# Column halves for all plain products but layer 0's projections, with other engine orders

### Which function is being tuned?

```python
# per batch row b (8 of them): x is 256 x 128, fp32
xn = layernorm(x)                                   # L0
q, k, v = xn @ query_mat, xn @ key_mat, xn @ value_mat      # 16 heads of 64
w = softmax(where(causal, q @ k.T * 64**0.5, -inf))
x = x + (w @ v).reshape(256, 1024) @ linear_m1 \
      + xn @ (ternary(weight) * alpha).T + bias
xn = layernorm(x)                                   # L1
q, k, v = [(xn @ w.T).reshape(16, 256, 64) for w in (wq, wk, wv)]   # no causal mask
q, k = apply_rope(q), apply_rope(k)
attn = (softmax(q @ k.T / 8) @ v).reshape(256, 1024) @ wo.T
# top-1 router: 8 experts, capacity 32 tokens each
disp, gate = route(xn, Wg)
moe = combine(gelu(dispatch(xn, disp) @ W1) @ W2, disp, gate)       # W1 128x512, W2 512x128 each
return x + attn + moe
```

### Which lines change?

`product` issues two matmuls, one for each half of the columns of the stationary operand, into the two halves of the partitions of the bank, and waits for what each half needs just ahead of it. Layer 0's Q, K and V and the small product `thr` use a new `whole`, which is `product` as it was. All four order tables are replaced, and with them the banks of the TensorE tasks.

```diff
--- before.py
+++ after.py
@@ -43,35 +43,36 @@
 
 
 PE_ORDER = """
-    xT0@01 Q.0@2 K.1@3 K.0@4 Q.1@5 S.2@67 S.3@10 S.0@23 K.2@4 thr@5 Q.2@6 Q.3@7 K.3@1 V.0.1@5 S.1@62 T.2@74 S.4@13 V.1.0@5 V.0.0@0
-    V.1.1@6 T.0@52 S.5@07 T.1@43 PV.0@2 PV.2@5 PV.1@6 T.4@31 T.3@42 out0.0@5 T.5@60 PV.4@7 PV.3@3 xT1.0@24 PV.5@1 k.0.1@5 k.0.0@6
-    out0.1@0 q.0.1@7 q.0.0@3 v.0.1@2 tk.0@41 xT1.1@56 v.0.0@0 logit@7 k.1.1@2 tq.0@56 k.1.0@3 place@4 q.1.1@1 v.1.0@0 v.1.1@5 tk.1@62
-    S.8@31 S.6@70 dT@65 xe@2 S.7@45 hid.0@3 q.1.0@1 T.8@62 hid.1@7 T.6@05 S.9@14 PV.8@6 PV.6@2 tq.1@05 hT@36 T.7@72 S.13@54 S.10@03
-    eo@6 T.9@71 S.11@42 S.12@06 PV.7@3 PV.9@1 T.13@57 T.10@23 out1.0@6 PV.10@1 T.12@03 T.11@42 PV.13@1 PV.12@7 PV.11@5 comb@3 out1.1@0
+    xT0@01 K.0@2 Q.0@3 K.1@4 K.2@5 Q.1@6 S.2@71 S.0@02 Q.2@3 thr@4 K.3@5 Q.3@6 V.1.1@7 S.1@43 V.1.0@2 V.0.0@5 V.0.1@6 T.2@70 S.3@14
+    T.0@52 S.5@37 T.1@60 PV.2@2 PV.0@4 PV.1@5 S.4@16 T.3@02 out0.0@4 T.5@53 PV.3@7 PV.5@2 xT1.0@01 T.4@64 q.0.1@3 k.0.0@5 PV.4@7
+    k.0.1@2 out0.1@0 v.0.0@1 q.0.0@6 tk.0@43 xT1.1@75 v.0.1@2 logit@0 v.1.1@1 q.1.0@5 place@7 k.1.1@6 k.1.0@3 xe@2 dT@10 tq.0@74
+    hid.0@2 hid.1@5 q.1.1@1 v.1.0@0 S.7@74 tk.1@36 S.9@10 hT@25 S.6@36 tq.1@42 eo@5 T.7@17 S.8@23 S.10@64 S.12@75 T.6@10 PV.7@2 comb@3
+    S.13@26 T.8@14 PV.6@0 PV.8@7 T.10@41 S.11@20 T.9@76 PV.10@1 T.13@45 T.12@60 PV.9@7 PV.13@5 T.11@21 PV.12@4 PV.11@3 out1.0@7
+    out1.1@0
 """
 
 ACT_ORDER = """
-    sq0 xTc0.0 Qc.0 Kc.1 Kc.0 Qc.1 exp.2.0 exp.2.1 exp.3.0 exp.0.0 Qc.3 Kc.2 exp.0.1 Vc.0.1 exp.3.1 exp.1.0 exp.1.1 tc.2.0 exp.4.1
-    tc.0.0 Vc.1.1 exp.4.0 oc.0 oc.2 exp.5.0 exp.5.1 tc.3.1 tc.3.0 tc.4.1 tc.5.1 tc.5.0 oc.4 oc.3 xTc1.0.1 vc.0.1 xTc1.1.1 xTc1.1.0
-    kc.0.0 vc.0.0 rexp qc.0.1 qc.0.0 vc.1.0 vc.1.1 kc.1.0 kc.1.1 exp.8.0 exp.8.1 xec exp.6.1 exp.6.0 exp.7.1 exp.7.0 gelu.0 gelu.1
-    exp.9.1 qc.1.0 hTc.1 exp.9.0 tc.7.1 exp.13.0 exp.10.0 exp.10.1 tc.9.1 exp.13.1 tc.9.0 exp.11.0 exp.12.1 exp.12.0 exp.11.1 tc.10.0
-    tc.13.1 tc.12.1 tc.11.1 tc.11.0 oc.12
+    sq0 xTc0.0 Kc.1 Kc.2 Qc.1 exp.2.0 Qc.2 exp.0.1 Qc.3 exp.0.0 exp.2.1 exp.1.0 exp.1.1 Vc.0.1 tc.2.1 tc.0.1 exp.3.1 exp.3.0 tc.1.1
+    oc.2 oc.0 exp.5.0 exp.5.1 tc.3.1 exp.4.1 exp.4.0 tc.5.0 oc.3 oc.5 xTc1.0.0 tc.4.0 tc.4.1 oc.4 vc.0.0 xTc1.1.1 xTc1.1.0 vc.0.1 rexp
+    vc.1.1 xec dTc.0 qc.0.0 qc.0.1 gelu.0 gelu.1 kc.1.0 exp.7.1 hTc.0 exp.7.0 exp.9.0 exp.6.0 exp.6.1 tc.7.0 tc.7.1 exp.9.1 exp.8.0
+    exp.8.1 exp.10.0 exp.10.1 exp.12.0 tc.8.1 exp.13.0 oc.6 exp.13.1 tc.10.1 exp.12.1 tc.9.1 exp.11.1 exp.11.0 tc.13.0 tc.12.1 tc.12.0
+    oc.13 tc.11.0 oc.12 oc.11
 """
 
 DVE_ORDER = """
-    ln0 xn.0 xTc0.1 max.2.0 max.2.1 thr0 max.3.0 rec.2.0 max.0.0 thr1 Qc.2 rec.2.1 rec.3.0 max.0.1 Kc.3 rec.0.0 max.3.1 rec.0.1
-    max.1.0 max.1.1 rec.3.1 max.4.1 rec.1.0 Vc.1.0 Vc.0.0 rec.1.1 tc.2.1 tc.0.1 rec.4.1 max.4.0 tc.1.1 tc.1.0 rec.4.0 max.5.0 max.5.1
-    oc.1 rec.5.0 tc.4.0 rec.5.1 x1.0 xn.1 xTc1.0.0 oc.5 rope.0.0.1 rope.0.0.0 x1.1 rope.1.0.1 xn.2 rope.1.0.0 kc.0.1 r0 r1 rope.0.1.1
-    rope.0.1.0 rope.1.1.1 r2 r3 max.8.0 max.8.1 dTc.0 max.6.1 rec.8.0 dTc.1 rec.8.1 max.6.0 max.7.0 rec.6.1 max.7.1 rec.6.0 rope.1.1.0
-    tc.8.0 tc.8.1 tc.6.0 rec.7.1 rec.7.0 tc.6.1 max.9.1 oc.8 max.9.0 oc.6 qc.1.1 rec.9.1 hTc.0 tc.7.0 max.13.0 rec.9.0 max.10.0
-    max.10.1 rec.13.0 max.13.1 rec.10.0 ys rec.10.1 max.11.0 rec.13.1 max.12.1 max.12.0 rec.11.0 oc.7 max.11.1 rec.12.1 oc.9 tc.10.1
-    rec.12.0 rec.11.1 oc.10 tc.13.0 tc.12.0 oc.13 oc.11 moe y.0 y.1
+    ln0 xn.0 xTc0.1 Kc.0 Qc.0 max.2.0 thr0 max.0.1 rec.2.0 thr1 max.0.0 Kc.3 rec.0.1 max.2.1 Vc.1.1 max.1.0 rec.0.0 rec.2.1 max.1.1
+    Vc.0.0 rec.1.0 Vc.1.0 tc.2.0 rec.1.1 max.3.1 max.3.0 tc.0.0 tc.1.0 rec.3.1 max.5.0 rec.3.0 max.5.1 oc.1 rec.5.0 max.4.1 rec.5.1
+    max.4.0 tc.3.0 rec.4.1 x1.0 rec.4.0 tc.5.1 xn.1 xTc1.0.1 rope.1.0.1 rope.0.0.0 rope.0.0.1 x1.1 xn.2 rope.1.0.0 kc.0.1 r0 r1 r2 r3
+    kc.0.0 rope.1.1.0 dTc.1 rope.0.1.0 rope.0.1.1 rope.1.1.1 vc.1.0 max.7.1 kc.1.1 max.7.0 max.9.0 rec.7.1 hTc.1 max.6.0 rec.7.0
+    max.6.1 rec.9.0 qc.1.1 max.9.1 rec.6.0 qc.1.0 rec.6.1 ys max.8.0 max.8.1 rec.9.1 max.10.0 max.12.0 rec.8.0 max.10.1 oc.7 rec.8.1
+    tc.6.0 rec.10.0 tc.6.1 rec.10.1 max.13.0 tc.8.0 rec.12.0 max.13.1 rec.13.0 max.12.1 oc.8 rec.13.1 tc.10.0 max.11.1 rec.12.1
+    max.11.0 tc.9.0 rec.11.1 tc.13.1 oc.10 rec.11.0 moe oc.9 tc.11.1 y.0 y.1
 """
 
 POOL_ORDER = """
-    xb nrm.2.0 wfs nrm.2.1 nrm.3.0 nrm.0.1 nrm.0.0 nrm.3.1 nrm.1.0 nrm.1.1 nrm.4.1 nrm.4.0 nrm.5.0 nrm.5.1 rs.1 rot.0.0.1 rot.0.0.0
-    rs.2 rot.1.0.1 rot.1.0.0 rot.0.1.1 rot.0.1.0 rot.1.1.1 nrm.8.0 nrm.8.1 nrm.6.1 nrm.6.0 rot.1.1.0 nrm.7.1 nrm.7.0 nrm.9.1 nrm.9.0
-    nrm.13.0 nrm.10.0 nrm.10.1 nrm.13.1 nrm.11.0 nrm.12.1 nrm.12.0 nrm.11.1
+    xb nrm.2.0 wfs nrm.0.1 nrm.2.1 nrm.0.0 nrm.1.0 nrm.1.1 nrm.3.1 nrm.3.0 nrm.5.0 nrm.5.1 nrm.4.1 rs.1 nrm.4.0 rot.1.0.1 rot.0.0.0
+    rot.0.0.1 rs.2 rot.1.0.0 rot.1.1.0 rot.0.1.0 rot.0.1.1 rot.1.1.1 nrm.7.1 nrm.7.0 nrm.9.0 nrm.6.0 nrm.6.1 nrm.9.1 nrm.8.0 nrm.8.1
+    nrm.10.0 nrm.10.1 nrm.12.0 nrm.13.0 nrm.13.1 nrm.12.1 nrm.11.1 nrm.11.0
 """
 
 
@@ -306,8 +307,15 @@
 
             def product(o, a, b, start=True, stop=True, needs=((), ())):
 
-                need(*needs[0], *needs[1])
-                return pe.matmul(o, a, b, start=start, stop=stop)
+                for c in range(2):
+                    need(*needs[c])
+                    half = slice(c * HALF, (c + 1) * HALF)
+                    last = pe.matmul(o[half, :], a[:, half], b, start=start, stop=stop)
+                return last
+
+            def whole(o, a, b):
+
+                return pe.matmul(o, a, b, start=True, stop=True)
 
             def keep_warm(n):
 
@@ -385,14 +393,14 @@
                     need_load(q_and_k_loaded[min(piece, 2)], 32 if piece >= 2 else 16)
                     for a in range(2):
                         col = (2 * (kind == "K") + a) * P
-                        last = product(o[:, a * T:(a + 1) * T], w0[:, piece, col:col + P], xT[0][:, :])
+                        last = whole(o[:, a * T:(a + 1) * T], w0[:, piece, col:col + P], xT[0][:, :])
                 elif kind == "V":
                     need(("xTc0", 0), ("xTc0", 1), *empty[0])
                     need_load(v_loaded, 32)
-                    last = product(o[:, :], xT[0][:, tok], w0[:, 4 + args[1], :])
+                    last = whole(o[:, :], xT[0][:, tok], w0[:, 4 + args[1], :])
                 elif kind == "thr":
                     need(("thr0",), *empty[0])
-                    last = product(o[:, 0:1], ones[:, :], thr[:, 0:1])
+                    last = whole(o[:, 0:1], ones[:, :], thr[:, 0:1])
                 elif kind == "S":
                     last = scores(args[0], held, empty)
                 elif kind == "T":
```

### What does the profiler show before the change?

One profiled execution on the slowest core, in us unless ns is written; L12 is line 12 of the kernel. 1 busy time (PEld: TensorE's weight loads), 2 busy tenths in 40 slices (PEclk: granted clock), 3 DMA queues, 4 the chain that ended last, 5 costly groups with the idle time before them and its releaser, 6 DMA issues.

```text
span 90.3 us, 2404 instructions; the slowest of 8 cores (88.2 to 90.3 us)
## 1 busy us (share of the span) xinstructions
PE 84.6 (94%) x934; PEld 65.3 (72%) x934; DVE 59.1 (65%) x211; ACT 56.6 (63%) x183; POOL 42.8 (47%) x46
## 2 busy tenths in 40 slices
PE   5999999999999999999999999999995799799990
PEld 5988798784599997674465674459983668689990
DVE  1421069989999442689799997799995158306331
ACT  5003699999999943002760879799999449509100
POOL 0000034899954820097709609959449346380000
PEclk9999999999999999999999999999999759999999
DMA  1989999999999940000096199373000000000002
GB/s 37 181 279 306 302 310 326 305 374 314 330 345 337 337 167 18 7 0 0 0 218 247 31 278 265 134 139 94 7 0 7 0 0 0 4 0 7 0 0 58
DMA packets 6155, 13.02 MB, mean 144 GB/s; under 512 B 512, under 2 KB 3328, under 8 KB 5760
## 3 DMA queue, kind: packets, MB, share of 16 engines
q1 hardware_dynamic: 6144, 12.87, 47.0%
HBM read 10.64 MB, written 1.18 MB: 131 GB/s over the span
## 4 chain that ended last, share of the span: by engine, by line
PE 84%; ACT 7%; DVE 4%; issue 1%
PE ps L310 37%; PE ps L323 11%; PE ps L336 8%; ACT prob L720 7%; PE ps L315 7%; PE ps L360 6%; PE ps L346 6%; PE ps L370 6%; PE ps L442 2%; DVE nmax L558 2%; DVE q L692 1%; DVE probT L690 1%; DVE qk L690 1%; ACT probT L742 1%; DVE xn L681 0%
## 5 line engine op out<-in xcount | busy, mean ns | idle before, releaser
L778 POOL TENSOR_TENSOR prob<-prob,rinv 128x512 f32<-128x512 f32 x28 | 28.6, 1039 | 16.1 <-DVE rinv L598 16.1
L720 ACT ACTIVATE prob<-ps,nmax 128x256 f32<-128x256 f32 (+1 forms) x64 | 28.1, 471 | 3.6 <-DVE nmax L558 3.4
L310 PE MATMUL ps<-w,xT 128*128 128x512 f32 x32 | 15.9, 614 | 0.0
L720 ACT ACTIVATION_READ_ACCUMULATOR prob<-ps,nmax 128x1 f32 x64 | 14.7, 229 | 0.0
L564 DVE CUSTOM_DVE_ANT_0 ps<-ps,mask 128x256 f32<-128x256 f32 (+1 forms) x32 | 10.4, 383 | 4.9 <-PE ps L346 4.9
L558 DVE TENSOR_REDUCE nmax<-ps 128x2 f32<-128x512 f32 x16 | 10.6, 682 | 4.1 <-PE ps L336 4.0
L742 ACT ACTIVATE probT<-ps 128x512 f32<-128x512 f32 x15 | 8.7, 621 | 4.4 <-PE ps L360 2.4
L336 PE MATMUL ps<-k,q 64*128 64x256 f32 x64 | 9.8, 430 | 1.7 <-ACT prob L720 1.7
L323 PEld LDWEIGHTS ps<-x_ident,prob 64*128 64x128 f32 x224 | 8.3, 139 | 4.0 <-POOL prob L778 2.7
L323 PE MATMUL ps<-x_ident,prob 64*128 64x64 f32 x224 | 9.6, 227 | 0.7 <-ACT prob L720 0.7
L690 DVE COPY probT<-ps 128x512 f32<-128x512 f32 x13 | 8.5, 678 | 1.5 <-PE ps L323 1.5
(11 more groups left out here) (98 smaller groups left out, 123.0 us busy)
## 6 DMA issues: line engine op xcount, KB each, us to landing
w<-in_w_dram SPq DMA_DIRECT2D x12, 256.0 KB, 6.9
we<-in_We_dram SPq DMA_DIRECT2D x1, 2048.0 KB, 17.1
we<-in_We_dram SPq DMA_DIRECT2D x2, 1024.0 KB, 20.8
k<-k SPq DMA_DIRECT2D x4, 256.0 KB, 4.0
v_by_token<-w SPq DMA_DIRECT2D x2, 512.0 KB, 4.8
v<-v_by_token SPq DMA_DIRECT2D x2, 512.0 KB, 5.2
w_out<-in_lin_dram SPq DMA_DIRECT2D x1, 512.0 KB, 7.9
cos_sin<-in_cos_sin_dram SPq DMA_DIRECT2D x1, 512.0 KB, 9.4
```

Of the source, the lines that this page charges most:

```text
L310: return pe.matmul(o, a, b, start=start, stop=stop)
L720: ins = act.activation(p[:, cols], o[:, cols], ACT.Exp, bias=nm[:, i:i + 1], scale=1.0 if u in C_UNITS else -1.0, accum_out=rs[:, i:i + 1])
L778: ins = pool.tensor_tensor(p, p, rinv[:, u, b, 0:n].unsqueeze(2).broadcast_to([P, n, 512 // n]), ALU.mult)
```

### How long did it take before?

| | us |
|---|---|
| median of 3 runs | 92.71 |
| lowest, highest run | 92.62, 104.4 |
| the profiled execution's own time | 92.5 |
| its span, slowest core | 90.3 |
| cores | 88.2 to 90.3 |
| TensorE busy | 84.6 (94%) |
| VectorE, ScalarE, GpSimd busy | 59.1, 56.6, 42.8 |

### What was predicted before the run?

The prediction took TensorE as the bound, busy 84.6 of 90.3 us. From 92.7 us it took 2.1 for gaps and clock and added 0.4 for column halves: 91.0 us, 89.0 to 93.2 in 8 of 10.

### Faster or slower?

| | before | after |
|---|---|---|
| lowest run, us | 92.62 | 87.78 |
| the profiled execution's own time | 92.5 | 87.92 |
| its span, slowest core | 90.3 | 85.8 |
| cores | 88.2 to 90.3 | 84.6 to 85.8 |
| TensorE busy | 84.6 | 81.3 |

A forecast was written before the change was run, and what follows sets the result against it.

The forecast's parts named there:

- term of +0.4 us for the column halves: Layer 1 products and output projections: a pair of halves costs slightly more than a full product, at most +1.0 us, taken as +0.4.
- term of 2.1 us for gaps and clock: Layer 1, 66 to 78 us: new orders win back half to two thirds of 3.9 us of TensorE gaps and low clock.
- some 20 us: Layer 1's 32 exponential activations of 0.46 us with their reads fill ScalarE this long, about as much as TensorE has left.
- the low clock, which the prediction half expected to come again: TensorE in layer 1: the granted clock, 0.63 behind the first gap and worth 1.3 us, may dip again.
- The place of the gelus: Layer 1: experts and gelus come before eight units of scores, so ScalarE no longer changes tables between exponentials; no separate size.
- Layer 0 looks even: Layer 0: the new orders neither gain nor lose time there.

### Why was the prediction wrong?

The forecast was 91.0 us (89.0 to 93.2); it measured 0.948 of the time before, 4.8 us less. The direction was right, the size not, and two of its terms missed.

**The main cause of the gain is the new orders.** In what follows, spans are those of cores whose mean granted clock was 0.96 or more. With the new orders alone, all products full, the median span was 87.0 us against 89.4 before and 85.35 after, and the slowest core took 87.4 against 90.4 and 86.1 us: the orders bring 3.0 of the 4.3 us of the slowest core, which sets the time. A part of this is the low clock that they take away: on cores that had none (clock 1.00) the orders brought 1.5 us (88.5 to 87.0) and the halves 1.65. Most of what the old order lost on the slowest core is one late release in layer 1: the scores of a unit (S.11) waited 1.68 us for a bank whose exponential (exp.13.1) stood behind three other tasks on ScalarE, and on some cores the low clock followed and made the next scores 3.24 instead of 2.00 us. Moving that exponential and its maximum forward, and nothing else, took the slowest core from 90.6 to 87.8 us (the median from 88.95 to 87.5). The new orders have no such wait: TensorE is busy 12.0 of 12.0 us from 66 to 78 us, where it was 9.6.

**The term of +0.4 us for the column halves failed in its sign.** It compared a pair of halves with rows of other products (130 against 123 ns), which are ordered and fed differently. Halves alone, on the old orders, took 1.25 us off the median span (88.15 against 89.4; 0.7 us on cores at clock 1.00, 88.5 to 87.8), and with the new orders 1.65 us. So the term was between -0.7 and -1.65 us. At the end of the kernel 12 products took 2.63 us as pairs and 2.89 us in full, 219 against 241 ns each. The chain's dense stretches, by which the prediction only cut the term from +1.0 to +0.4 us, showed at least that a pair isn't dearer: in the kernel before, 48 records of 64 columns took 2.84 us and 24 full ones 2.89 us. The Trainium skill, TensorEngine Tiling (Array Packing), Key Properties, says that different tiles can load weights and multiply in parallel. The 219 against 241 ns fit that, but no run here shows that it is the cause. The Trainium skill also says there that a change of tiling mode drains TensorE; the halves have the shape of the products with the values (128 x 64), but no run here separates such a drain.

**The term of 2.1 us for gaps and clock was too small, for a reason that the trace of the kernel before holds.** The prediction took only 2.1 of 3.9 us (2.4 of gaps, 1.5 of clock), as ScalarE would need "some 20 us" for the exponentials of layer 1, about what TensorE had left. That came from adding records that overlap: an exponential's activation has a record of 0.46 us and its read one of 0.21, but in the timeline one follows the other at 0.45 us for both. The first and the last exponential of layer 1 in the kernel after (its core 7):

```profile
57.43 0.47 ACT L728 ACTIVATE prob<-ps,nmax 128x256 f32<-128x256 f32 x1
57.80 0.19 ACT L728 ACTIVATION_READ_ACCUMULATOR prob<-ps,nmax 128x1 f32 x1
57.89 0.47 ACT L728 ACTIVATE prob<-ps,nmax 128x256 f32<-128x256 f32 x1
...
74.98 0.49 ACT L728 ACTIVATE prob<-ps,nmax 128x256 f32<-128x256 f32 x1
75.33 0.22 ACT L728 ACTIVATION_READ_ACCUMULATOR prob<-ps,nmax 128x1 f32 x1
```

All 32 activations take 32 x 0.45 = 14.4 us, and with the copies between them 18.1 us, where TensorE had 26.0 us left (57.4 to 83.4 us). So ScalarE, though the scores began 3 us later, ended its exponentials at 75.6 us against 77.3 before. The whole 2.4 us of gaps between 66 and 78 us went, for 0.9 us of new ones between 54 and 62 us, and the low clock, which the prediction half expected to come again, did not: no undisturbed core of a kernel with the new orders (28 after, 12 with full products) shows it. The 3.9 us less these 0.9 are 3.0 us, what the slowest core gained by the orders alone, in place of 2.1.

**The place of the gelus was the wrong reason for a right direction.** The prediction put weight on the experts' work and ScalarE's two table loads standing inside the exponentials. Moving the experts ahead in the old order made the kernel 3.8 us slower, by new waits of 0.5 to 1.3 us, the first of them for the routing, and with the gelus as copies, so that both loads were gone, the span was 88.7 against 88.95 us. The loads of 1.28 us each fell in time in which ScalarE would have waited for VectorE: with the copies it stood idle for 2.24 us there, waiting for a maximum. By the Trainium skill, ScalarE: Activation LUTs, What ACT_TABLE_LOAD costs, a load takes 1283 ns, and the records here are 1.28 us; its drain of 1380 ns on top does not show (in the kernel before the load starts at 59.04 us, 0.02 us after the last read ends, and gelu at 60.33 us, 0.01 us behind the load).

**"Layer 0 looks even" held in the traces**, where both kernels are at the same work at 43 us. A kernel with layer 0 in the old order and the rest in the new took 87.1 us against 85.35: it reached layer 1's first scores 1.3 to 1.8 us later. At least 0.7 us of that are two waits of TensorE at the joint of the two orders, where a transpose takes the bank that the product before it has just filled and nothing covers its copy. What the order of layer 0 itself is worth stays open.

### What carries over to other kernels?

Where engines run fixed orders and TensorE waits for a bank, look for the task that empties it and what stands ahead of that task on its engine: here one exponential, three places too late, cost the slowest core 2.8 us, where all orders anew brought 3.0. Where two orders are joined, look whether a task takes a bank that the one before it has just filled. Read an engine's throughput from the starts in the timeline, not from the sum of record lengths, and compare two forms of a product in stretches where TensorE waits for nothing. Before blaming an engine for its load, ask what it would have waited for without it.

### What did the runs show of the hardware?

- A product over the full array, split into its two column halves, became cheaper, not dearer: 219 ns for the pair against 241 ns (fp32, 128 moving columns in both), in kernels that differ only in the form of the products. Over 512 moving columns the difference is smaller: 488 against 497 ns of busy time.
- The same gap of 1.68 us ahead of the same task left the clock at its full level on some cores of the kernel before and at its lower level (1.2 GHz) for part of the stretch behind it on others (0.63 granted from 70 to 74 us), in the same launch and the same program. With TensorE's first piece taken off, its work ended 1.0 to 1.5 us later on the cores with the low clock.
- TensorE's first products, 24 records, took 4.41 us on one core of the kernel after and 5.49 on another in the same launch, so moments of different cores compare only with that piece taken off.
